# Attention 0 of a six-layer macaron block: quads written out, row groups and paired banks on the max side

### What does this kernel compute?

```python
q = jnp.concatenate([q_c, _apply_rope(q_e, cos, sin)], axis=-1)
k = jnp.concatenate([k_c, _apply_rope(k_e, cos, sin)], axis=-1)
scores = jnp.einsum('bhqd,bhkd->bhqk', q, k) * scale
scores = jnp.where(causal[None, None], scores, -jnp.inf)
att = jax.nn.softmax(scores, axis=-1)
y = jnp.einsum('bhqk,bhkd->bhqd', att, v)
y = y.transpose(0, 2, 1, 3).reshape(b, t, c)
return y @ Wc
```

### What does the change do?

The max side no longer uses masked copies. The transposed queries of a group are copied once (qn_a, now two buffers), and each head's matmul takes its own 24 rows at partition 0, 32, 64 or 96 of qn_a and kT_m. Two heads' matmuls stand behind each other and write to two neighbouring banks; one VectorE reduction reads both. An MX step thus covers two heads and takes two of the four banks, starting at an even one; there are 80 a quad where there were 160. GpSimd's masks of the score side stay. The loop over the middle quads is written out, with constants in place of registers. Some steps move by a few places, the high and low parts of the attention's output go to a tile of their own (yeT), and waits are adapted.

```diff
         with ExitStack() as s:
-            qn_a = sb("qn_a", [P, GW], F32R, s)
+            qn_a0 = sb("qn_a0", [P, GW], F32R, s)
         sb("region_cwpad", [P, GW])
         b1T = sb("b1T", [P, E0 * CH])
...
             kstack = sb("kstack", [P, TILES, 4, HR], F32R, s)
-            qT_m = sb("qT_m", [P, 2, 4, GW], F32R, s)
+            yeT = sb("yeT", [P, 2, 4, GW], F32R, s)
             vq = sb("vq", [P, TILES, 3 * 9 + 32], F32, s)
...
         qT_b = [[xT_lo[:, hd * GW:(hd + 1) * GW] for hd in range(4)], [qT_b1[:, 0, :], qT_b1[:, 1, :], qT_b2[:, 0, :], qT_b2[:, 1, :]]]
+        qn_a = (qn_a0[:], yeT[:, 0, GROUPS - 1, :])
...
         BLOCKS = TILES * (TILES + 1) // 2
         LAG = 76
+        ALIGN, CUT = LAG - 0.5, LAG + 7
...
-                    build = max(tb - 2 * BLOCKS, base - 56 + 4 * g) if g < 3 else base + 12
+                    build = max(tb - 2 * BLOCKS, base - 52 + 4 * g) if g < 3 else base + 12
                     add(build, "RAW", g)
                     add(build + 1, "BUILD", g)
-                    add(start - 10, "TQ", g)
-                    add(start - 7 if g else base, "TK", g)
+                    add(start - 7 if g else base - 1, "TQ", g)
+                    add(start - 7 + 0.01 if g else base - 0.99, "TK", g)
                     done = before[g]
-                    add(start - 6, "MASK", "TQ", g, 0)
-                    add(start - 5, "MASK", "TQ", g, 1)
                     for t in range(GT):
                         width = g * GT + t + 1
-                        for hd in range(4):
-                            for c in range(g + 1):
-                                k0, k1 = width * c // (g + 1) * P, width * (c + 1) // (g + 1) * P
-                                add(m_at(done), "MX", g, t, hd, c, k0, k1, item)
+                        for c in range(g + 1):
+                            k0, k1 = width * c // (g + 1) * P, width * (c + 1) // (g + 1) * P
+                            for pair in range(2):
+                                add(m_at(done), "MX", g, t, pair, c, k0, k1, item)
                                 item += 1
-                                done += (k1 - k0) / P / 4
+                                done += (k1 - k0) / P / 2
...
             steps = sorted(steps, key=lambda s: s[0])
 
-            placed, users = [], []
+            placed, last, cursor, quad = [], [None] * 4, 0, 0
+            of = lambda step: "T" if step[2] in ("TQ", "TK") else step[2]
             for step in steps:
-                if step[2] in ("TQ", "TK", "MX", "TB", "TO", "YT", "WC", "P1", "P2", "P3", "P4"):
-                    placed.append((step, len(users) % 4, users[-4] if len(users) > 3 else None))
-                    users.append(step)
+                if step[0] > quad * BLOCKS + ALIGN:
+                    cursor, quad = 0, quad + 1
+                if step[2] == "MX":
+                    cursor += cursor % 2
+                    bank = cursor % 4
+                    pair = [last[bank], last[bank + 1]]
+                    same = None not in pair and of(pair[0]) == of(pair[1])
+                    placed.append((step, bank, [max(pair, key=steps.index)] if same else pair))
+                    last[bank] = last[bank + 1] = step
+                    cursor += 2
+                elif step[2] in ("TQ", "TK", "TB", "TO", "YT", "WC", "P1", "P2", "P3", "P4"):
+                    bank = cursor % 4
+                    placed.append((step, bank, [last[bank]]))
+                    last[bank] = step
+                    cursor += 1
                 else:
-                    placed.append((step, None, None))
+                    placed.append((step, None, []))
             return placed
...
         EARLY = -50
 
-        def a0_walk(eng, act_on, first, last, quad_of=lambda quad: quad):
+        def a0_walk(eng, act_on, first, last):
             for (at, quad, kind, *args), bank, before_it in a0_order:
                 if first <= at < last:
-                    act_on(eng, quad_of(quad), kind, args, bank, before_it and (quad_of(before_it[1]), *before_it[2:]))
-
-        def a0_window(eng, act_on, start):
-
-            a0_walk(eng, act_on, start, LAG)
-            with eng.Fori(0, QUADS - 1) as q:
-                a0_walk(eng, act_on, BLOCKS + LAG, 2 * BLOCKS + LAG, lambda quad: q + (quad - 1))
-            a0_walk(eng, act_on, 3 * BLOCKS + LAG, 5 * BLOCKS)
+                    act_on(eng, quad, kind, args, bank, [(b[1], *b[2:]) for b in before_it if b])
 
         MX_CREDIT = 1000
-        MXS, SS = 160, 160
+        MXS, SS = 80, 160
 
         def a0_wait_bank(pe, before_it):
 
-            if before_it is None:
-                return
-            quad, kind, g, *rest = before_it
+            for quad, kind, g, *rest in before_it:
+                a0_wait_user(pe, quad, kind, g, rest)
+
+        def a0_wait_user(pe, quad, kind, g, rest):
             if kind == "MX":
                 pe.wait_ge(mx_done, MXS * quad + rest[-1] + 1 + MX_CREDIT)
...
 
         def a0_pe_step(pe, quad, kind, args, bank, before_it):
+            if kind == "MX" and args[1] == args[2] == args[3] == 0:
+                wait_apart(pe, tqk_done, 8 * quad + 2 * args[0] + 2, pe_turn)
             a0_wait_bank(pe, before_it)
             if kind in ("TQ", "TK"):
                 g, = args
@@ -1168,15 +1177,16 @@
                     last = nc.tensor.transpose(ps[:, bank, t * P:(t + 1) * P], src[:, g * GT + t, :, :].rearrange("p h k -> p (h k)").bitcast(F32), identf[:])
                 last.then_inc(tqk_ps, 1)
             elif kind == "MX":
-                g, t, hd, c, k0, k1, item = args
-                if t == hd == c == 0:
-                    pe.wait_ge(qm_done, 8 * quad + 2 * g + 2)
-                    pe.wait_ge(tqk_done, 8 * quad + 2 * g + 2)
-                o = ps[:, bank, 0:k1 - k0]
+                g, t, pair, c, k0, k1, item = args
+                pe.sem_inc(pe_turn, 1)
+                w = k1 - k0
                 diag = k1 == (g * GT + t + 1) * P
-                last = nc.tensor.matmul(o, qT_m[:, g % 2, hd, t * P:(t + 1) * P], kT_m[:, k0:k1], start=True, stop=not diag)
+                for i in range(2):
+                    rows = slice(32 * (2 * pair + i), 32 * (2 * pair + i) + QUAD_K)
+                    last = nc.tensor.matmul(ps[:, bank + i, 0:w], qn_a[g % 2][rows, t * P:(t + 1) * P], kT_m[rows, k0:k1], start=True, stop=not diag)
                 if diag:
-                    last = nc.tensor.matmul(o[:, k1 - k0 - P:], cmaskT[:], identb[:], start=False, stop=True)
+                    for i in range(2):
+                        last = nc.tensor.matmul(ps[:, bank + i, w - P:w], cmaskT[:], identb[:], start=False, stop=True)
                 last.then_inc(mx_ps, 1)
             elif kind == "TB":
...
                 for t in range(GT):
                     w = slice(t * P, (t + 1) * P)
-                    last = split3(pe, ps[:, bank, w], qT_m[:, 0, g, w], qT_m[:, 1, g, w], wc_hi[:], wc_lo[:])
+                    last = split3(pe, ps[:, bank, w], yeT[:, 0, g, w], yeT[:, 1, g, w], wc_hi[:], wc_lo[:])
                 last.then_inc(wc_ps, 1)
             elif kind == "P1":
...
                     nc.scalar.activation(kT_m[:, g * GW:(g + 1) * GW], ps[:, bank, :], ACT.Copy).then_inc(tqk_done, 1)
                 else:
-                    if not first or g:
-                        act.wait_ge(qm_done, 8 * quad + 2 * g)
-                    nc.scalar.activation(qn_a[:], ps[:, bank, :], ACT.Copy).then_inc(tqk_done, 1)
+                    nc.scalar.activation(qn_a[g % 2][:], ps[:, bank, :], ACT.Copy).then_inc(tqk_done, 1)
...
             elif kind == "P3":
                 route0_act(act, f0b_r)
 
         def a0_dve_step(dve, quad, kind, args, bank, before_it):
             if kind == "MX":
-                g, t, hd, c, k0, k1, item = args
+                g, t, pair, c, k0, k1, item = args
                 dve.wait_ge(mx_ps, MXS * quad + item + 1)
-                nc.vector.tensor_reduce(out=mx0[:, g % 2, t, hd, c:c + 1], in_=ps[:, bank, 0:k1 - k0], axis=AX.X, op=ALU.max).then_inc(mx_done, 1)
+                nc.vector.tensor_reduce(out=mx0[:, g % 2, t, 2 * pair:2 * pair + 2, c:c + 1], in_=ps[:, bank:bank + 2, 0:k1 - k0], axis=AX.X, op=ALU.max).then_inc(mx_done, 1)
             elif kind == "MC":
                 g, = args
-                dve.wait_ge(mx_done, MXS * quad + 8 * (g + 1) * (g + 2) + MX_CREDIT)
+                dve.wait_ge(mx_done, MXS * quad + 4 * (g + 1) * (g + 2) + MX_CREDIT)
                 nc.vector.tensor_reduce(out=mxm0[:, g % 2, :, :], in_=mx0[:, g % 2, :, :, 0:g + 1], axis=AX.X, op=ALU.max).then_inc(mxc_done, 1)
             elif kind == "NM":
...
             elif kind == "MASK":
                 of, g, pair = args
-                loaded, moved, src = (tqk_done, qm_done, qn_a[:]) if of == "TQ" else (tb_done, bm_done, qn_b[:])
+                loaded, moved, src = tb_done, bm_done, qn_b[:]
                 if not pair:
```

(8 more changed lines are left out.)

### What did one profiled run look like?

The page is one execution under the profiler, slowest core; times in us unless marked ns, Lnnn a source line. Parts: engine busy times, 40 slices in busy tenths (PEclk is TensorE's granted clock), DMA queues, the critical chain, the costliest instruction groups (busy, mean ns, idle before and its releaser), DMA issues.

```text
span 1617.0 us, 25550 instructions
## 1 busy us (share of the span) xinstructions
PE 1465.1 (91%) x7612; PEld 1032.7 (64%) x7612; DVE 1140.1 (71%) x2429; ACT 965.1 (60%) x1647; POOL 374.1 (23%) x470
## 2 busy tenths in 40 slices
PE   4999996999999999999989999878988799878887
PEld 3787774555555555555557787666766588766666
DVE  6567776976766767677327778778787677867765
ACT  3678862166666666666768888644543355444454
POOL 7000003223132130310000002844443000034444
PEclk9999997999999999999989999989998799999999
DMA  6111100000000000000003111122221100022222
GB/s 190 37 40 53 40 27 1 1 1 2 1 3 1 1 3 1 1 1 1 1 28 125 47 52 40 66 79 78 104 80 59 39 13 19 28 79 80 104 79 79
DMA packets 23949, 68.08 MB, mean 42 GB/s; under 512 B 2592, under 2 KB 13088, under 8 KB 19552
## 3 DMA queue, kind: packets, MB, share of 16 engines
q1 hardware_dynamic: 23120, 66.67, 11.9%
q10 hardware_dynamic: 720, 0.04, 0.0%
HBM read 65.26 MB, written 1.44 MB: 41 GB/s over the span
## 4 chain that ended last, share of the span: by engine, by line
PE 68%; DVE 18%; ACT 6%; issue 6%; POOL 1%; DVEq 0%; DMA 0%; ACTq 0%; POOLq 0%
PE ps L457 12%; PE ps L458 11%; PE ps L459 11%; PE ps L1199 9%; PE ps L1177 9%; PE ps L1157 9%; DVE hs L936 3%; DVE mx L1307 2%; ACT hs_hi L880 2%; DVE xn L433 1%; PE ps L1574 1%; DVE hs_lo L912 1%; PE ps L1201 1%; PE ps L1179 1%; DVE nt L419 1%
## 5 line engine op out<-in xcount | busy, mean ns | idle before, releaser
L1307 DVE TENSOR_REDUCE mx<-ps 128x1 f32<-128x512 f32 (+3 forms) x640 | 352.5, 605 | 136.2 <-PE ps L1177 84.5
L1287 ACT ACTIVATE prob<-ps 128x512 f32<-128x512 f32 (+3 forms) x640 | 304.1, 535 | 152.4 <-PE ps L1199 75.4
L1177 PE MATMUL ps<-kT_m,qT_m 128*128 128x512 f32 (+3 forms) x640 | 231.2, 429 | 4.5 <-POOL qT_m L1365 1.9
L724 ACT ACTIVATE h<-ps,b1T 128x512 f32<-128x512 f32 x256 | 165.7, 682 | 74.6 <-PE ps L459 65.0
L735 DVE TENSOR_TENSOR h_lo<-h,h_hi 128x1024 fp32r<-128x1024 f32 x128 | 158.8, 1242 | 46.1 <-ACT h_hi L729 45.9
L1177 PEld LDWEIGHTS ps<-kT_m,qT_m 128*128 128x128 f32 x640 | 117.7, 197 | 111.6 <-DVE mx L1307 89.0
L912 DVE TENSOR_TENSOR hs_lo<-hs,hs_hi 128x512 fp32r<-128x512 f32 x136 | 121.3, 892 | 86.5 <-ACT hs_hi L880 85.5
L834 POOL TENSOR_TENSOR sgw<-sg,cwb1a 128x512 f32<-128x512 f32 x64 | 87.6, 1372 | 302.0 <-ACT sg L898 300.1
L1157 PE MATMUL ps<-prob,vq 128*32 128x512 f32 (+3 forms) x1280 | 149.9, 541 | 0.0
L880 ACT ACTIVATE hs_hi<-hs 128x512 fp32r<-128x512 f32 x136 | 85.7, 630 | 102.9 <-DVE hs L936 95.3
L729 ACT ACTIVATE h_hi<-h 128x1024 fp32r<-128x1024 f32 x128 | 135.8, 1061 | 6.3
(11 more groups left out here) (231 smaller groups left out, 2933.2 us busy)
## 6 DMA issues: line engine op xcount, KB each, us to landing
cwb<-cwd SPq DMA_DIRECT2D x32, 512.0 KB, 3.5
cwb1a<-cwd SPq DMA_DIRECT2D x16, 1024.0 KB, 4.7
cwb1b<-cwd SPq DMA_DIRECT2D x16, 1024.0 KB, 4.7
wraw<-in_W SPq DMA_DIRECT2D x16, 256.0 KB, 3.3
m1raw<-in_m SPq DMA_DIRECT2D x1, 3264.0 KB, 11.8
tabq<-in_rope SPq DMA_DIRECT2D x8, 256.0 KB, 3.1
tabk<-in_rope SPq DMA_DIRECT2D x4, 512.0 KB, 4.3
a0raw<-in_a0down SPq DMA_DIRECT2D x1, 1536.0 KB, 11.1
```

Of the source, the lines that this page charges most:

```text
L724: nc.scalar.activation(h[:, c, :], ps[:, c, :], ACT.Gelu, bias=b1T[:, e * CH + c:e * CH + c + 1]).then_inc(h_done, 1)
L1177: last = nc.tensor.matmul(o, qT_m[:, g % 2, hd, t * P:(t + 1) * P], kT_m[:, k0:k1], start=True, stop=not diag)
L1287: nc.scalar.activation(prob[:, (u % 2) * 4 + hd, jd * P:], ps[:, 4 + i % 3, jd * P:], ACT.Exp, scale=SCALE0).then_inc(exp0_done, 1)
L1307: nc.vector.tensor_reduce(out=mx0[:, g % 2, t, hd, c:c + 1], in_=ps[:, bank, 0:k1 - k0], axis=AX.X, op=ALU.max).then_inc(mx_done, 1)
```

### How fast was the old version?

| | |
|---|---|
| time, median of 3 runs | 1620.74 us (1618.34 to 1624.32) |
| profiled execution, its own time | 1618.77 us |
| its span | 1617.0 us |
| busy PE, PEld | 1465.1 us (91%), 1032.7 us (64%) |
| busy DVE, ACT, POOL | 1140.1 us (71%), 965.1 us (60%), 374.1 us (23%) |
| mean granted TensorE clock | 0.959 of full |
| max-side matmuls L1177 | 640, from 274.2 to 772.1 us |

### What did the forecast say?

TensorE was taken to bound attention 0 from about 340 to 780 us, VectorE's maxima mostly the ramp before. Gains of 36 + 5 + 8 = 49 us, less 7 for bank waits, left 42: 1579 us, range 1545 to 1610.

### What happened to the run time?

The edit cost 2.7% of the run time.

The changed kernel takes 1666.16 us, median of four runs (1658.71 to 1673.53), against 1622.53 us for the kernel before on the same chip. The ratio is 1.0266, with a 95% interval of 1.0217 to 1.0315: it is slower by 2.2 to 3.2%. The profiled execution took 1658.71 us, with a span of 1657.0 us and a mean granted clock of 0.936, where it was 0.959.

A forecast was written before the change was run, and what follows sets the result against it.

The forecast's parts named there:

- TensorE sets the pace between 340 and 780 us: Attention 0: TensorE bounds this stretch; max-side matmuls are 23.8% of 610 us, 145 us, 0.227 us for each of 640.
- Two heads overlap; half of 73 us is left, 36 us: Max-side matmuls of attention 0: full overlap of 320 pairs saves 73 us; half counted, for weight loads and tiling changes.
- The ramp gains 5 us from larger reductions, 8 us from masks and loop: Ramp before TensorE sets the pace: some 60 paired VectorE reductions save 5 us; dropped GpSimd masks and loop turns, 8.
- 7 us for pairs that wait for two banks: Attention 0: 7 us taken off the gain, as pairs wait for two free banks with VectorE busy over four fifths.
- The slower side: Max-side pairs: no overlap, two tiling changes each cost 64 us against 13 us gained, near 1672 us; slower, chance 0.10.

### Why was the prediction wrong?

The forecast was 1579 us, a gain of 42; the kernel took 1666 us, a loss of 44. The main cause of the loss is the pairing of PSUM banks on the max side: with single banks and everything else of the change kept, the kernel took 1640.95 us, 25 us less. Median times in us of four kernels that share the new order of steps and the written-out loop:

| | single banks | paired banks |
|---|---|---|
| 128 rows, masked copies | 1633.49 | 1660.33 |
| 24 rows in row groups | 1640.95 | 1666.16 |

Pairing costs 27 or 25 us, row groups 7 or 6 us. The 95% interval of each time is some 4 to 8 us to either side, so the pairing's cost is clear and the row groups' is near the noise. From the kernel before, one way to 1666 us is: loop written out, -10 us; new order of steps, with two heads as one step, +20 us; row groups for masked copies, +7 us; paired banks, +25 us.

**"TensorE sets the pace between 340 and 780 us": right.** With the loop written out and nothing else changed, TensorE was busy for 129.20 of the 129.25 us of a quad.

**"Two heads overlap; half of 73 us is left, 36 us": this step failed, and was the largest error, 43 us.** The overlap is real: a pair holds TensorE for 0.42 us, and 0.66 us when both heads are put on the same rows. But two 128-row matmuls behind the scores take only 0.47 us, as the trace shows their weights being loaded while the matmuls ahead still run. So 0.05 us is won there, 0.15 us where a pair follows the values, and 0.19 us is lost at the two scores before a pair, which grew from 0.47 to 0.66 us. The trace shows weight loads idle for 0.24 to 0.41 us at each change between 24-row and 128-row matmuls. By the Trainium skill, "TensorEngine Tiling (Array Packing)", section "Key Properties", a change of the tiling mode drains TensorE; the trace agrees, with these waits. I had named the change of tiling, but took half of the overlap as its price where it is nearly all. At full clock with single banks, a quad is 132.8 us in row groups and 133.9 us with masked copies: 1 us won in each. Even that isn't overlap: TensorE was busy for 131.8 us of the one and 131.1 us of the other, and idle for 0.9 against 2.8 us; 1.2 us of the difference is one wait for masked copies, which the row groups don't need. The ramp gives the gain back: 349.2 against 345.4 us to the first copy of the output.

**"The ramp gains 5 us from larger reductions, 8 us from masks and loop": the gain in the ramp didn't come, and the clock was put at nothing.** One reduction of two banks does save 0.15 us (1.22 against 1.37 us). But the ramp ended at 344.6 us, not 334.1. The granted clock was 0.54 of full there on average, against 0.91 before; with the loop alone written out it was 0.86, and the ramp ended at 339.9 us. With row groups and single banks the ramp ran at 0.50 with TensorE busy for 59 of 60 us, and TensorE's max side was 68.5% of the chain there, where VectorE's maxima had been 66.8% before. The loop written out alone gave 10 us, mostly through two waits of 3.3 and 3.5 us at its turns and the half clock behind them, which I hadn't seen.

**"7 us for pairs that wait for two banks": right in kind, and mis-sized, 25 us measured.** Four banks hold only two pairs. The transposes of the output and of the shifted queries take one bank, the next pair has to start at an even one, and so it wants the banks of the pair right before it. With 128-row matmuls the clock was full in all three quads, and the cost can be read: with paired banks TensorE idles for 5.8 us and not 2.8 in the first quad, each quad is 5 us longer, and the ramp 7 us. In row groups TensorE idles for 3.9 and not 0.9 us, and a quad at full clock is 3 us longer (135.5 against 132.8). The two other quads took 143.3 and 146.0 us, with 27 and 24 us at half clock; that is 18 us of the 24 by which the last copy of the output comes later than with single banks. In the paired kernel with 128-row matmuls no such fall came, so this part isn't the pairing's alone. Even starts alone took the time from 1640.95 to 1651.61 us, in the profiled execution through 65 us at half clock and with no more idle time in the first quad (0.9 us). So part of the 25 us is waiting and part is the clock, and why the clock fell stays open. The Trainium skill, the same page, section "Gotcha 1: PSUM Pressure", says that row tiling raises PSUM pressure. Here the waits followed the pairing and not the row groups: the longest in a quad were 0.75 us in row groups with paired banks, 0.97 us with 128-row matmuls and paired banks, and 0.40 us in row groups with single banks.

**Not seen: the order of the steps, 20 us.** The change does more than move steps by a few places: it takes chunks before heads, and two heads with both their diagonal masks as one step. This cost 1633.49 against 1613.87 us with 128 rows and single banks. It shows as 134 instead of 129 us a quad, of which 2.8 us are idle time of TensorE, against 0.1 us, mostly one wait of 1.2 us for GpSimd's masked copies and one of 0.84 us for an operand of the scores. Which part of the order does the rest wasn't tried. In that kernel GpSimd's masks also come late for the first group; moving masks and transposes between the two places changed the paired kernel by only 3 us (1663.01 and 1660.33 us).

**The slower side had the wrong reason.** I gave it no overlap and full price for the tiling, 1672 us. The time is near that by luck: overlap happened, and banks, order and clock made the loss.

### What carries over to other kernels?

Before packing matmuls into row groups, ask what a matmul costs between its neighbours by starts, not by its own duration: here two hidden-load matmuls cost 0.47 us, the packed pair 0.42 us, and the neighbours of the other tiling paid 0.19 us. Don't make a buffer's unit larger than its single users: two slots of two banks with odd users among them lost 25 us against four slots of one. And where a stage sits near the clock's lower level, read the granted clock of each stretch before counting a gain there.

### What did the runs show of the hardware that I had not expected?

- The clock can be at its lower level, 1.2 GHz, while TensorE is busy nearly all the time: 59.02 of 60 us in the ramp with row groups and single banks, and 40.00 of 40 us with both heads on one row group (in the slowest of that kernel's runs). With 128-row matmuls in the same order the ramp had 0.83, although TensorE was busy for only 49.56 of 60 us.
- The clock can fall in the middle of a dense stage, and waits of TensorE alone don't tell when. The changed kernel has the same wait of 0.75 us in each quad, and went to half clock for 27 and 24 us behind two of the three. With even starts and single reductions it was at half clock for 38 and 27 us, with no wait above 0.40 us. Between the first copies of the output the clock fell in four of the five kernels with 24-row matmuls, and in none of the four with 128-row matmuls and no loop, though TensorE waited up to 1.2 us at once there. In the kernel before, it fell at the end of waits of 3.3 and 3.5 us, for some 4 and 8 us. What lowers it was not isolated.
- Written-out code of four quads cost nothing against a loop; it gained 10 us.
